# Low halves of two small tensors made by POOL in place, query packs issued high parts first

## The chip, the cores and the metric

The kernel runs on one core of a Trainium2 chip. The metric is device time in microseconds (us) of one execution. TensorE (PE) multiplies, ScalarE (ACT) and VectorE (DVE) read and write both memories, GpSimd (POOL) works on SBUF alone, and SyncE (SP) issues every DMA, one after the other, on one queue.

## The reference

```python
# x: (2, 2048, 576), context: (2, 128, 576), 16 heads of 36 channels
enc, vip = ctx[:, :128 - 136], ctx[:, 128 - 136:]   # 120 text keys, 8 vip keys
q  = heads(x @ Wq.T)
k, v   = heads(enc @ Wk.T), heads(enc @ Wv.T)
kv, vv = heads(vip @ Wk_vip.T), heads(vip @ Wv_vip.T)
out     = merge(softmax(q @ k.T / 6) @ v)
vip_out = merge(softmax(q @ kv.T / 6) @ vv)
return out @ Wo.T + vip_out @ Wo_vip.T + x
```

The sequence end is taken as (128 - 136), so the text keys are the first 120 of each batch and the vip keys the last 8.

## The kernel before, in words

Tokens go in **units** of 256 tokens of one batch, 16 units in all: eight steps `j` of two batches `b`. The middle six steps are one loop that each engine runs by itself; the engines meet only at semaphores. Products are made precise by splitting an operand into a high part (rounded, fp32r) and a low part (the rest), and by two or three matmuls in place of one.

While unit u is at its scores and values, every engine also works on the queries of unit u+1 and on the output projection of unit u-1 (`last_unit`). The order on each engine is written out by hand in `unit`. PE's order in a unit, which the text below follows:

- `queries` 0 of u+1; `scores` 0 and 1 of u (they need all query packs and the maxima, `packed` and `max_in`); `queries` 1 and 2; `scores` 2; `values` 0; `guide` 0 (a first pass of scores, of which DVE takes the row maxima); `values` 1; `spread` 0 and 1 of u-1 (a matmul that copies the inverse of each softmax sum to the rows of its head); `scores` 3; `guide` 1; `queries` 3; `guide` 2; `values` 2; `spread` 2; then the rest of the queries, scores, guides and values, with the output projection of u-1 between them, and `turn_max` of u+1 near the end.
- SP's order: load of x, load of the residual, three small query packs (`pack_last`), heads 0, six large query packs (`pack`), two DMAs of the maxima (`bring_max`), heads 1, vip 0, heads 2, sums, vip 1, heads 3, tails, store.

The result of attention stands in `o_raw` with 36 channels on 36 partitions. SP brings it over to `o_all`, where channels and heads lie as the output projection needs them: channels 0 to 31 by `bring_heads`, channels 32 to 35 of all 16 heads by `bring_tails` (4 partitions, 64 rows of 1 KB), all counted by the semaphore `repacked`. Once `repacked` is full, DVE multiplies `o_all` by the spread inverses (`normalise`), ACT takes the high part (`high_heads`, `ot_hi`), POOL the low part (`low_heads`, `ot_lo`). ACT's `keep` 0 of the next unit overwrites `o_raw` and so waits for the same full count; after it ACT goes on to the exponentials of pair 3.

The tails' chunk `ot_hi[:, FULL]` is half full of data: partitions 0 to 63 hold the high part and 64 to 127 the low part, so that one matmul does both. Before, DVE makes that low part (`low_tails`, L1125) from partitions 0 to 63 and writes it to 64 to 127. In the same way `r_pair` holds the high part of the inverse sums on partitions 0 to 31 and the low part on 32 to 63, which DVE makes (`low_inverse`, L1108) after ACT's copy (L947).

Of the kernel before, what the change touches and what calls it, by code (L numbers as in the profile page):

```python
# [71 lines left out]
def build(nc, dram, out):  # L72
# [39 lines left out]
    with ExitStack() as ctx:  # L112
# [67 lines left out]
        def st(name, shape, dt=F32):  # L180
# [19 lines left out]
         kvip_ps, kvip_raw, kvip_turned, kraw_rdy, khi_rdy, klo_rdy, marks_rdy, pick_rdy, kpacked, kdiag0_rdy, kdiag1_rdy,  # L200
         kraw_zero, pair_zero, tail_zero, v_ps, vhi_rdy, vlo_rdy, vvip_ps, vvip_raw, vvip_turned, vv_rdy, diag_rdy, vw_ps,
         vwhi_rdy, vwlo_rdy, wqhi_rdy, wqlo_rdy, wohi_rdy, wolo_rdy, wqlo_last) = (
            sem(n) for n in ("ld_ident", "ld_wkv", "ld_wv", "ld_wvv", "ld_wov", "ld_wo", "ld_wq", "ld_small",
                             "vst_zero", "vst_const", "ktext_ps", "ktext_rdy", "kvip_ps", "kvip_raw", "kvip_turned",
                             "kraw_rdy", "khi_rdy", "klo_rdy", "marks_rdy", "pick_rdy", "kpacked", "kdiag0_rdy",
                             "kdiag1_rdy", "kraw_zero", "pair_zero", "tail_zero", "v_ps", "vhi_rdy", "vlo_rdy", "vvip_ps",
                             "vvip_raw", "vvip_turned", "vv_rdy", "diag_rdy", "vw_ps", "vwhi_rdy", "vwlo_rdy",
# [44 lines left out]
        XPARTS = 3  # L252
        REPACKS = 16 * (FULL + 1 + BATCHES)
        x_src = dram["xt"]
# [37 lines left out]
        def _(sp):  # L292
# [16 lines left out]

            def pack(j, b, a):  # L310

                u = BATCHES * j + b
                if a == 0:
                    sp.wait_ge(qhi_rdy, CHUNKS * (u + 1))
                    sp.wait_ge(qlo_rdy, CHUNKS * (u + 1))
                high, low = (words(q[a * HD:(a + 1) * HD]).rearrange("p c n -> p (c n)") for q in (q_hi, q_lo))
                heads = slice(a * CHUNKS, (a + 1) * CHUNKS)
                sp.dma_start(words(q_pack[0:LOROW, b, heads, :]).rearrange("p h n -> p (h n)"),  # L318
                             high[:, None, :].to_broadcast([HD, PAIRED, CHUNKS * TOK])).then_inc(packed[b], 16)
                sp.dma_start(words(q_pack[LOROW:MAXROW, b, heads, :]).rearrange("p h n -> p (h n)"), low).then_inc(packed[b], 16)  # L320

# [50 lines left out]
            def unit(j, b, last):  # L372
                u = BATCHES * j + b
                nj, nb = next_unit(j, b)
                more = not (last and b == 1)
                if not last:
                    sp.wait_ge(xlo_rdy, XPARTS * (u + 2))
                    load_x(j + 1, b)
                if has_last(j, b):
                    load_residual(*last_unit(j, b))  # L380
                if more:
                    pack_last(nj, nb)
                bring_heads(j, b, 0)
                if more:
                    for a in range(PARTS):
                        pack(nj, nb, a)
# [53 lines left out]
            pack_last(0, 0)  # L440
            for part in range(PARTS):
                pack(0, 0, part)
            bring_max(0, 0)
# [19 lines left out]
        def _(pe):  # L463
# [139 lines left out]
            def unit(j, b, last):  # L603
# [187 lines left out]
        def _(pool):  # L791
# [20 lines left out]
            def low_heads(j, b, i):  # L812
# [41 lines left out]
            def unit(j, b, last):  # L854
# [15 lines left out]
                second_weights(0)  # L870
                low_probs(j, b, 1)
                second_weights(1)
                low_probs(j, b, 2)
# [5 lines left out]
                low_probs(j, b, 4)  # L879
                last_low(2)  # L880
                second_weights(4)
                next_split(0)
# [9 lines left out]
            steps(pool, step)  # L892
            for i in range(TURNS):
                low_heads(*END, i)


        @block.scalar
        def _(act):
# [164 lines left out]
        def _(dve):  # L1063
# [33 lines left out]
            def invert(j, b):  # L1097

                u = BATCHES * j + b
                dve.wait_ge(sums_in, 16 * (u + 1))  # L1100
                reach(dve, rhi_rdy, u)
                nc.vector.reciprocal(r_inv, r_sum).then_inc(recip_rdy, 1)

            def low_inverse(j, b):

                u = BATCHES * j + b
                dve.wait_ge(rhi_rdy, u + 1)
                nc.vector.tensor_tensor(r_pair[2 * HEADS:4 * HEADS], r_inv, r_pair[0:2 * HEADS], ALU.subtract).then_inc(rlo_rdy, 1)  # L1108

            def normalise(j, b, i, end=False):  # L1110
# [3 lines left out]
                if i == 0:  # L1114
                    dve.wait_ge(repacked, REPACKS * (u + 1))
                    if isinstance(u, int) and u == 0:
                        dve.wait_ge(tail_zero, 1)
# [3 lines left out]
            def low_tails(j, b):  # L1121

                u = BATCHES * j + b
                dve.wait_ge(othi_rdy, TURNS * (u + 1))
                nc.vector.tensor_tensor(ot_hi[REST:P, FULL], o_all[0:REST, FULL], ot_hi[0:REST, FULL], ALU.subtract).then_inc(tail_rdy, 1)  # L1125

# [9 lines left out]
            def unit(j, b, last):  # L1136
# [26 lines left out]
                next_queries(1)  # L1163
                if before:
                    low_inverse(*last_unit(j, b))
                next_queries(2)
# [12 lines left out]
                next_maximum(4, 5)  # L1179
                if before:  # L1180
                    low_tails(*last_unit(j, b))
                next_maximum(6)
# [88 lines left out]

            nc.vector.memset(o_all[REST:P, FULL], 0.0).then_inc(tail_zero, 1)

            def step(j, last):
# [3 lines left out]
            invert(*END)  # L1278
            low_inverse(*END)
            for i in range(TURNS):  # L1280
                normalise(*END, i, end=True)
            low_tails(*END)
            for t in range(BLK):
# [70 lines left out]
```

## Time and profile before

| | |
|---|---|
| median of 3 runs | 538.02 us (537.18 to 542.36) |
| the profiled execution | 542.71 us, its span 540.9 us |
| PE busy | 497.8 us, 92% of the span |
| DVE, POOL, ACT busy | 348.5, 293.1, 291.4 us |
| PE's clock over the span | 0.959 of full |
| DMA moved | 83.64 MB, mean 155 GB/s |

The profiled execution is 4.7 us above the median, near the slowest of the three runs. Times within a timeline count from the start of the span. "L1119" is line 1119 of the kernel. A timeline row gives start, duration, engine, line, operation, output and inputs, and in brackets the idle time ahead of it and what ended that. SPq rows are the time in which SP's queue issues a DMA, not the transfer.

### The profile page before, as it was taken

To read this page: it belongs to the slowest core of one execution; us is meant where nothing else is said; L and a number is where in the kernel's file an instruction comes from. 1 tells how busy PE (TensorE), PEld (TensorE's weight loads), DVE (VectorE), ACT (ScalarE), POOL (GpSimd) and SP (SyncE) were. 2 spreads that over 40 slices of the span, in tenths; PEclk is the share of its full clock that TensorE was granted. 3 is DMA by queue.
4 is the path that set the end of the run, shared out by engine and by line. 5 is a ranking of instruction groups with operands and counts; after the bars stand their busy time and mean duration, and the time that the engine had idled before them with its cause. 6 is when DMAs were issued, how large, how long until landed. Compare 5 with 4: busy or idle time off the path is not lost.

```text
span 540.9 us, 10946 instructions
## 1 busy us (share of the span) xinstructions
PE 497.8 (92%) x3460; PEld 456.8 (84%) x3460; DVE 348.5 (64%) x739; ACT 291.4 (54%) x585; POOL 293.1 (54%) x253
## 2 busy tenths in 40 slices
PE   6899497979999999999999999999999999997867
PEld 5485385869999999999999999999999999996857
DVE  0445155664868777777777686868595959595551
ACT  0321165572838475756566565747484838473730
POOL 2353254492747566564747383929292938372711
PEclk9989898789999999999999999999999999999788
DMA  8954665434556555656565655565655555645332
GB/s 252 321 165 122 199 174 146 123 87 97 164 153 171 151 172 150 175 139 185 138 176 150 167 153 153 161 159 148 158 160 152 165 153 161 162 115 159 90 81 83
DMA packets 36611, 83.64 MB, mean 155 GB/s; under 512 B 4795, under 2 KB 20779, under 8 KB 36591
## 3 DMA queue, kind: packets, MB, share of 16 engines
q1 hardware_dynamic: 36591, 83.39, 56.3%
q8 instruction: 11, 0.18, 0.1%
q14 instruction: 9, 0.07, 0.0%
HBM read 30.68 MB, written 9.44 MB: 74 GB/s over the span
## 4 chain that ended last, share of the span: by engine, by line
PE 65%; DMA 11%; SPq 10%; DVE 4%; POOL 4%; ACT 3%; issue 3%; DVEq 0%; ACTq 0%; POOLq 0%
PE o_bank L599 21%; PE q_bank L487 20%; PE v_bank L545 9%; DMA q_pack<-rows 5%; PE s_bank L533 5%; PE q_bank L506 5%; DMA raw_q<-in_wq 2%; DVE o_raw L1094 2%; SPq L318 2%; DMA o_all<-o_raw 2%; PE o_bank L560 2%; PE o_bank L749 2%; POOL p_lo L810 1%; POOL wo_lo L825 1%; DMA q_pack<-q_lo 1%
## 5 line engine op out<-in xcount | busy, mean ns | idle before, releaser
L810 POOL TENSOR_TENSOR p_lo<-p_raw,p_hi 128x512 fp32r<-128x512 f32 x128 | 167.0, 1310 | 184.9 <-ACT p_hi L929 180.9
L487 PE MATMUL q_bank<-x_hi,wq_hi 128*117 128x256 f32 (+1 forms) x400 | 116.3, 293 | 2.2 <-DVE wq_lo L1221 1.9
L1094 DVE TENSOR_TENSOR o_raw<-v_bank,o_raw 36x512 f32<-36x512 f32 x128 | 87.4, 693 | 39.3 <-ACT o_raw L938 36.8
L487 PE MATMUL q_bank<-x_hi,wq_lo 128*117 128x256 f32 (+1 forms) x400 | 111.4, 287 | 0.0
L938 ACT COPY o_raw<-v_bank 46x512 f32<-46x512 f32 x128 | 72.6, 580 | 65.5 <-PE v_bank L545 65.3
L1081 DVE TENSOR_REDUCE neg_max<-q_bank 128x3 f32<-128x360 f32 (+1 forms) x160 | 88.9, 555 | 15.9 <-PE q_bank L506 9.5
L599 PE MATMUL o_bank<-wo_hi,ot_hi 128*128 128x288 f32 x310 | 95.3, 308 | 3.5 <-POOL ot_lo L818 2.2
L487 PE MATMUL q_bank<-x_lo,wq_hi 128*117 128x256 f32 (+1 forms) x320 | 91.8, 287 | 0.0
L599 PE MATMUL o_bank<-wo_lo,ot_hi 128*128 128x288 f32 x310 | 91.1, 300 | 0.0
L928 ACT ACTIVATE p_raw<-s_bank 128x512 f32<-128x512 f32 x128 | 76.7, 600 | 19.8 <-PE s_bank L533 12.8
L545 PE MATMUL v_bank<-p_hi,v_st 128*100 128x256 f32 x256 | 69.7, 294 | 11.1 <-DVE o_raw L1094 6.0
L487 PEld LDWEIGHTS q_bank<-x_hi,wq_hi 128*117 128x117 f32 (+1 forms) x400 | 73.4, 184 | 5.7 <-issue 3.7
L929 ACT ACTIVATE p_hi<-s_bank 128x512 fp32r<-128x512 f32 x128 | 76.1, 594 | 0.0
L599 PE MATMUL o_bank<-wo_hi,ot_lo 128*128 128x288 f32 x248 | 74.7, 301 | 0.0
L487 PEld LDWEIGHTS q_bank<-x_hi,wq_lo 128*117 128x117 f32 (+1 forms) x400 | 73.5, 184 | 0.0
L914 ACT CAST q_hi<-q_bank 117x256 fp32r<-117x256 f32 (+1 forms) x80 | 30.4, 380 | 75.8 <-PE q_bank L487 67.0
L1068 DVE TENSOR_TENSOR q_lo<-q_bank,q_hi 117x256 fp32r<-117x256 f32 (+1 forms) x80 | 34.0, 425 | 55.7 <-ACT q_hi L914 54.8
L545 PE MATMUL v_bank<-p_lo,v_st 128*100 128x256 f32 x256 | 67.1, 284 | 0.0
L599 PEld LDWEIGHTS o_bank<-wo_hi,ot_hi 128*128 128x128 f32 x310 | 59.9, 193 | 4.2 <-issue 2.4
L533 PE MATMUL s_bank<-q_pack,k_pack 112*128 112x256 f32 x256 | 51.4, 293 | 11.5 <-DMA q_pack<-rows 9.2
L506 PE MATMUL q_bank<-k_diag,q_hi 117*128 117x384 f32 (+1 forms) x160 | 60.7, 384 | 1.3 <-DVE q_lo L1068 0.3
L599 PEld LDWEIGHTS o_bank<-wo_lo,ot_hi 128*128 128x128 f32 x310 | 59.9, 193 | 0.0
(110 smaller groups left out, 870.3 us busy)
## 6 DMA issues: line engine op xcount, KB each, us to landing
q_pack<-q_hi SPq DMA_DIRECT2D x48, 360.0 KB
x_raw<-in_xt SPq DMA_DIRECT2D x16, 640.0 KB, 6.8
resid<-in_x SPq DMA_DIRECT2D x16, 576.0 KB, 3.9
q_pack<-q_lo SPq DMA_DIRECT2D x48, 180.0 KB
out<-resid SPq DMA_DIRECT2D x15, 576.0 KB, 5.6
o_all<-o_raw SPq DMA_DIRECT2D x64, 128.0 KB
o_all<-o_raw SPq DMA_DIRECT2D x48, 64.0 KB
raw_a<-in_wk SPq DMA_DIRECT2D x4, 288.0 KB, 4.1
```

What stands on the lines that cost most here:

```text
L487: mm = pe.matmul(bank[0:m, 0:TOK], w[0:k, kk, at:at + m], x[0:k, kk, :], start=(n == 0), stop=(n == len(terms) - 1))
L506: mm = pe.matmul(bank[:, 0:PARTS * KEYS], q_hi[0:SIZES[c], slot(c), t * P:(t + 1) * P], k_diag[0:SIZES[c], b, slot(c), :, :], start=True, ...
L533: mm = pe.matmul(s_bank[k % 2][:, a, :], k_pack[:, at, b, :], q_pack[0:QROWS, b, at, :], start=True, stop=True)
L545: mm = pe.matmul(v_bank[k % 2][0:VC, a, :], v_st[:, b, h, :], p[:, k % RING, a, :], start=(p is p_hi), stop=(p is p_lo))
L599: mm = pe.matmul(out_bank[t, end][n][:, 0:HALF], o, w, start=(i == 0), stop=(i == len(terms) - 1))
L810: nc.gpsimd.tensor_tensor(p_lo[:, k % RING], p_raw[:, k % RING], p_hi[:, k % RING], ALU.subtract).then_inc(plo_rdy, 1)
L928: nc.scalar.activation(p_raw[:, k % RING], s_bank[k % 2][:], ACT.Exp, scale=SCALE)
L929: nc.scalar.activation(p_hi[:, k % RING], s_bank[k % 2][:], ACT.Exp, scale=SCALE).then_inc(phi_rdy, 1)
L938: nc.scalar.copy(o_raw[:, 2 * k:2 * k + 2, :], v_bank[k % 2][0:KEPT]).then_inc(kept, 1)
L1068: nc.vector.tensor_tensor(q_lo[0:SIZES[c], slot(c), :], q_bank[QUERY_AT[is_first(j, b)][c]][0:SIZES[c], 0:TOK], q_hi[0:SIZES[c], slot(c), ...
L1081: nc.vector.reduce_max(neg_max[:, t, 0, to], bank[:, :, 0:ENC], AX.X, negate=True)
L1094: nc.vector.tensor_tensor(o_raw[0:HD, 2 * k:2 * k + 2, :], v_bank[k % 2][LO_AT:VC], o_raw[0:HD, 2 * k:2 * k + 2, :], ALU.add).then_inc(add ...
```

## The change

Three things are edited.

1. The low part of the inverse sums goes from DVE to POOL. POOL reads and writes the same partitions 32 to 63: ACT copies the high part twice (to 0 to 31 and to 32 to 63), the places of sums and inverses in `rows` are exchanged, and POOL subtracts in place, between its second and third `low_probs`. It waits there for its own earlier work, for ACT, and for its own result.
2. The low part of the tails goes from DVE to POOL, in place on partitions 64 to 127. For that `bring_tails` issues a second DMA of the same 64 rows to the upper half, the full count of `repacked` grows by 16, and the matrix `pick` spreads the inverses to the upper half as well. POOL does it behind the last `low_heads`.
3. `pack` issues the three high packs first, on a wait for the high parts alone, and then the three low packs. In the last unit `spread` 2 stands ahead of `values` 2 on PE.

```diff
-        r_inv, r_sum = rows[0:32], rows[32:64]
+        r_sum, r_inv = rows[0:32], rows[32:64]
...
-        REPACKS = 16 * (FULL + 1 + BATCHES)
+        REPACKS = 16 * (FULL + 2 + BATCHES)
...
-            def pack(j, b, a):
-                u = BATCHES * j + b
-                if a == 0:
-                    sp.wait_ge(qhi_rdy, CHUNKS * (u + 1))
-                    sp.wait_ge(qlo_rdy, CHUNKS * (u + 1))
...
+            def pack(j, b):
+                u = BATCHES * j + b
+                for part, done, rows_in, copies in ((q_hi, qhi_rdy, slice(0, LOROW), PAIRED), (q_lo, qlo_rdy, slice(LOROW, MAXROW), 1)):
+                    sp.wait_ge(done, CHUNKS * (u + 1))
+                    for a in range(PARTS):
...
             def bring_tails(j, b):
-                reach(sp, tail_rdy, BATCHES * j + b)
-                sp.dma_start(o_all[0:REST, FULL, :], o_raw[32:HD, :, :]).then_inc(repacked, 16)
+                u = BATCHES * j + b
+                sp.wait_ge(add_rdy, PAIRS * (u + 1))
+                reach(sp, tail_rdy, u)
+                for half in range(2):
+                    sp.dma_start(o_all[half * REST:(half + 1) * REST, FULL, :], o_raw[32:HD, :, :]).then_inc(repacked, 16)
...
+                    last_spread(2)
                     values(j, b, 2)
-                    last_spread(2)
...
+            def low_inverse(j, b):
+                pool.wait_ge(rhi_rdy, BATCHES * j + b + 1)
+                part = r_pair[2 * HEADS:4 * HEADS]
+                nc.gpsimd.tensor_tensor(part, r_inv, part, ALU.subtract).then_inc(rlo_rdy, 1)
+                pool.wait_ge(rlo_rdy, BATCHES * j + b + 1)
+            def low_tails(j, b):
+                u = BATCHES * j + b
+                pool.wait_ge(otlo_rdy[2], u + 1)
+                part = ot_hi[REST:P, FULL]
+                nc.gpsimd.tensor_tensor(part, o_all[REST:P, FULL], part, ALU.subtract).then_inc(tail_rdy, 1)
+                pool.wait_ge(tail_rdy, u + 1)
...
-                nc.scalar.copy(r_pair[0:2 * HEADS], r_inv).then_inc(rhi_rdy, 1)
+                nc.scalar.copy(r_pair[0:2 * HEADS], r_inv)
+                nc.scalar.copy(r_pair[2 * HEADS:4 * HEADS], r_inv).then_inc(rhi_rdy, 1)
...
-                nc.vector.tensor_tensor(r_pair[2 * HEADS:4 * HEADS], r_inv, r_pair[0:2 * HEADS], ALU.subtract).then_inc(rlo_rdy, 1)
...
-                nc.vector.tensor_tensor(ot_hi[REST:P, FULL], o_all[0:REST, FULL], ot_hi[0:REST, FULL], ALU.subtract).then_inc(tail_rdy, 1)
```

SP's queue from the large query packs of one unit to its store, in the first step. `q_hi` and `q_lo` are the high and low query parts, the last `o_all` rows ahead of `out` the tails. Before:

```order
L318 DMA q_pack<-q_hi 72x1x1280
L320 DMA q_pack<-q_lo 36x1280
L318 DMA q_pack<-q_hi 72x1x1280
L320 DMA q_pack<-q_lo 36x1280
L318 DMA q_pack<-q_hi 72x1x1280
L320 DMA q_pack<-q_lo 36x1280
...
L356 DMA o_all<-o_raw 64x1x256
L343 DMA o_all<-o_raw 128x1x256
L348 DMA o_all<-o_raw 64x1x256
L370 DMA out<-resid 128x1152
```

And now:

```order
L320 DMA q_pack<-q_hi 72x1x1280 x3
L320 DMA q_pack<-q_lo 36x1280 x3
L326 DMA q_pack<-rows 2x16x256
...
L359 DMA o_all<-o_raw 64x1x256
L343 DMA o_all<-o_raw 128x1x256
L351 DMA o_all<-o_raw 64x1x256 x2
L373 DMA out<-resid 128x1152
```

The packs are grouped, and one more DMA of 64 rows stands between the last heads and the store.

POOL's instructions in the loop, from its second `low_probs` on. Before:

```order
L810 TENSOR_TENSOR p_lo<-p_raw,p_hi 128x512 [waits phi_rdy]
L809 REGISTER_ALU
L810 TENSOR_TENSOR p_lo<-p_raw,p_hi 128x512 [waits phi_rdy]
...
L820 TENSOR_TENSOR ot_lo<-o_all,ot_hi 128x256 [waits othi_rdy]
L796 ISA
L799 TENSOR_TENSOR x_lo<-x_raw,x_hi 128x512 [waits xhi_rdy]
```

And now:

```order
L811 TENSOR_TENSOR p_lo<-p_raw,p_hi 128x512 [waits phi_rdy]
L825 ISA [waits plo_rdy]
L827 TENSOR_TENSOR r_pair<-rows,r_pair 32x256 [waits rhi_rdy]
L810 REGISTER_ALU [waits rlo_rdy]
L811 TENSOR_TENSOR p_lo<-p_raw,p_hi 128x512 [waits phi_rdy]
...
L821 TENSOR_TENSOR ot_lo<-o_all,ot_hi 128x256 [waits othi_rdy]
L835 TENSOR_TENSOR ot_hi<-o_all,ot_hi 64x256 [waits otlo_rdy2]
L797 ISA [waits tail_rdy]
L800 TENSOR_TENSOR x_lo<-x_raw,x_hi 128x512 [waits xhi_rdy]
```

Each of the two moved subtractions stands behind a wait for POOL's own instruction ahead of it, and the instruction after it waits for the result.

## Rows read from the trace of the kernel before

**Rows 1.** Busy time over the repeating middle: stretch, engines, PE's clock, DMA share, GB/s

```profile
124.50:493.00 368.50, 360.82 (x2728) 345.09 (x2727) 273.76 (x581) 226.69 (x459) 217.41 (x180) 1.00 0.57 155
```

**Rows 2.** Timeline of PE in one middle unit

```profile
302.24 0.74 PE L533 MATMUL s_bank<-q_pack,k_pack 112*128 112x256 f32 x4 [0.33 <-DMA q_pack<-rows]
...
307.43 0.64 PE L560 MATMUL o_bank<-r_pair,pick 128*128 128x256 f32 x4
...
310.09 0.44 PE L506 MATMUL q_bank<-k_diag,q_hi 117*128 117x384 f32 x1
```

**Rows 3.** Timeline of DVE in the same unit

```profile
305.92 0.92 DVE L1108 TENSOR_TENSOR r_pair<-rows,r_pair 32x256 fp32r<-32x256 f32 x1
...
307.97 0.69 DVE L1119 TENSOR_TENSOR o_all<-o_bank,o_all 128x512 f32<-128x512 f32 x1
308.69 0.69 DVE L1094 TENSOR_TENSOR o_raw<-v_bank,o_raw 36x512 f32<-36x512 f32 x1
...
309.86 0.17 DVE L1082 TENSOR_REDUCE neg_max<-q_bank 128x3 f32<-128x24 f32 x1
```

**Rows 4.** Timeline of ACT in the same unit

```profile
305.48 0.41 ACT L947 CAST r_pair<-rows 32x256 fp32r<-32x256 f32 x1 [0.29 <-DVE rows L1102]
306.27 0.37 ACT L914 CAST q_hi<-q_bank 117x256 fp32r<-117x256 f32 x1 [0.38 <-PE q_bank L487]
...
308.02 0.57 ACT L938 COPY o_raw<-v_bank 46x512 f32<-46x512 f32 x1
```

**Rows 5.** Timeline of SP's queue in the same unit, tails and packs

```profile
302.22 0.66 SPq L348 DMA_DIRECT2D o_all<-o_raw  x1
...
314.91 0.85 SPq L318 DMA_DIRECT2D q_pack<-q_hi  x1
...
316.63 2.92 SPq L318 DMA_DIRECT2D q_pack<-q_hi  x1
```

**Rows 6.** Timelines of SP's queue and DVE at the kernel's end

```profile
520.07 0.65 SPq L348 DMA_DIRECT2D o_all<-o_raw  x1
...
523.36 0.41 DVE L1108 TENSOR_TENSOR r_pair<-rows,r_pair 32x256 fp32r<-32x256 f32 x1 [0.47 <-ACT r_pair L947]
...
524.82 1.29 DVE L1119 TENSOR_TENSOR o_all<-q_bank,o_all 128x512 f32<-128x512 f32 x2 [1.04 <-DMA o_all<-o_raw]
```

**Rows 7.** All DMA packets from 522.5 to 523.0 us

```profile
DMA packets 46, 0.17 MB, mean 338 GB/s; under 512 B 0, under 2 KB 12, under 8 KB 46
```

**Rows 8.** Timelines of SP's queue and DVE in the first and last of fourteen units

```profile
133.85 0.67 SPq L348 DMA_DIRECT2D o_all<-o_raw  x1
...
140.32 0.69 DVE L1119 TENSOR_TENSOR o_all<-o_bank,o_all 128x512 f32<-128x512 f32 x1
...
497.42 0.76 SPq L348 DMA_DIRECT2D o_all<-o_raw  x1
...
502.46 0.69 DVE L1119 TENSOR_TENSOR o_all<-o_bank,o_all 128x512 f32<-128x512 f32 x1 [1.43 <-PE o_bank L560]
```

**Rows 9.** Timeline of POOL in a middle unit

```profile
304.02 2.54 POOL L810 TENSOR_TENSOR p_lo<-p_raw,p_hi 128x512 fp32r<-128x512 f32 x2 [8.82 <-ACT p_hi L929]
...
320.96 0.73 POOL L802 TENSOR_TENSOR x_hi<-x_raw,x_hi 64x256 fp32r<-64x256 f32 x1
321.85 1.28 POOL L810 TENSOR_TENSOR p_lo<-p_raw,p_hi 128x512 fp32r<-128x512 f32 x1 [0.16 <-POOL x_hi L802]
```

**Rows 10.** The chain that ended last, second unit: start, us, what

```profile
101.89 1.30 POOL p_lo L810
...
117.25 1.37 POOL wo_lo L825
...
118.66 2.53 PE o_bank L599 x9
```

**Rows 11.** Busy time in two stretches of the last unit, columns as above

```profile
504.00:507.00 3.00, 1.73 (x12) 1.53 (x13) 1.99 (x3) 3.00 (x7) 2.52 (x3) 0.95 0.60 195
507.00:510.00 3.00, 3.00 (x15) 3.00 (x15) 2.04 (x3) 2.36 (x5) 3.00 (x3) 0.50 0.22 45
```

More of the change, by code:

```diff
@@ L200, in build @@
          kvip_ps, kvip_raw, kvip_turned, kraw_rdy, khi_rdy, klo_rdy, marks_rdy, pick_rdy, kpacked, kdiag0_rdy, kdiag1_rdy,
-         kraw_zero, pair_zero, tail_zero, v_ps, vhi_rdy, vlo_rdy, vvip_ps, vvip_raw, vvip_turned, vv_rdy, diag_rdy, vw_ps,
+         kraw_zero, pair_zero, v_ps, vhi_rdy, vlo_rdy, vvip_ps, vvip_raw, vvip_turned, vv_rdy, diag_rdy, vw_ps,
          vwhi_rdy, vwlo_rdy, wqhi_rdy, wqlo_rdy, wohi_rdy, wolo_rdy, wqlo_last) = (
@@ L205, in build @@
                              "kraw_rdy", "khi_rdy", "klo_rdy", "marks_rdy", "pick_rdy", "kpacked", "kdiag0_rdy",
-                             "kdiag1_rdy", "kraw_zero", "pair_zero", "tail_zero", "v_ps", "vhi_rdy", "vlo_rdy", "vvip_ps",
+                             "kdiag1_rdy", "kraw_zero", "pair_zero", "v_ps", "vhi_rdy", "vlo_rdy", "vvip_ps",
                              "vvip_raw", "vvip_turned", "vv_rdy", "diag_rdy", "vw_ps", "vwhi_rdy", "vwlo_rdy",
@@ L308, in pack_last @@
                                  words(src[PARTS * HD:PARTS * HD + LASTR, 1:CHUNKS, :])).then_inc(last_packed[b], 16)
-            def pack(j, b, a):
+            def pack(j, b):
                 u = BATCHES * j + b
-                if a == 0:
-                    sp.wait_ge(qhi_rdy, CHUNKS * (u + 1))
-                    sp.wait_ge(qlo_rdy, CHUNKS * (u + 1))
[L316 to L320, printed above, removed]
+                for part, done, rows_in, copies in ((q_hi, qhi_rdy, slice(0, LOROW), PAIRED), (q_lo, qlo_rdy, slice(LOROW, MAXROW), 1)):
+                    sp.wait_ge(done, CHUNKS * (u + 1))
+                    for a in range(PARTS):
+                        src = words(part[a * HD:(a + 1) * HD]).rearrange("p c n -> p (c n)")
+                        if copies > 1:
+                            src = src[:, None, :].to_broadcast([HD, copies, CHUNKS * TOK])
+                        heads = slice(a * CHUNKS, (a + 1) * CHUNKS)
+                        sp.dma_start(words(q_pack[rows_in, b, heads, :]).rearrange("p h n -> p (h n)"), src).then_inc(packed[b], 16)
             def bring_max(j, b):
@@ L384, in unit @@
                 if more:
-                    for a in range(PARTS):
-                        pack(nj, nb, a)
+                    pack(nj, nb)
                     bring_max(nj, nb)
@@ L440, in _ @@
             pack_last(0, 0)
-            for part in range(PARTS):
-                pack(0, 0, part)
+            pack(0, 0)
             bring_max(0, 0)
@@ L871, in unit @@
                 low_probs(j, b, 1)
+                if before:
+                    pool.wait_ge(plo_rdy, PAIRS * (BATCHES * j + b) + 2)
+                    low_inverse(*last_unit(j, b))
                 second_weights(1)
@@ L880, in unit @@
                 last_low(2)
+                if before:
+                    low_tails(*last_unit(j, b))
                 second_weights(4)
@@ L892, in _ @@
             steps(pool, step)
+            pool.wait_ge(plo_rdy, PAIRS * (BATCHES * STEPS))
+            low_inverse(*END)
             for i in range(TURNS):
                 low_heads(*END, i)
+            low_tails(*END)
         @block.scalar
@@ L1100, in invert @@
                 dve.wait_ge(sums_in, 16 * (u + 1))
-                reach(dve, rhi_rdy, u)
+                reach(dve, rlo_rdy, u)
                 nc.vector.reciprocal(r_inv, r_sum).then_inc(recip_rdy, 1)
-            def low_inverse(j, b):
-                u = BATCHES * j + b
-                dve.wait_ge(rhi_rdy, u + 1)
-                nc.vector.tensor_tensor(r_pair[2 * HEADS:4 * HEADS], r_inv, r_pair[0:2 * HEADS], ALU.subtract).then_inc(rlo_rdy, 1)
             def normalise(j, b, i, end=False):
@@ L1115, in normalise @@
                     dve.wait_ge(repacked, REPACKS * (u + 1))
-                    if isinstance(u, int) and u == 0:
-                        dve.wait_ge(tail_zero, 1)
                 part = o_all[:, 2 * i:2 * i + 2]
                 nc.vector.tensor_tensor(part, sel_bank[end][i].rearrange("p (c n) -> p c n", n=TOK), part, ALU.mult).then_inc(mult_rdy, 1)
-            def low_tails(j, b):
-                u = BATCHES * j + b
-                dve.wait_ge(othi_rdy, TURNS * (u + 1))
-                nc.vector.tensor_tensor(ot_hi[REST:P, FULL], o_all[0:REST, FULL], ot_hi[0:REST, FULL], ALU.subtract).then_inc(tail_rdy, 1)
             def output(j, b, t, n, end=False):
@@ L1163, in unit @@
                 next_queries(1)
-                if before:
-                    low_inverse(*last_unit(j, b))
                 next_queries(2)
@@ L1179, in unit @@
                 next_maximum(4, 5)
-                if before:
-                    low_tails(*last_unit(j, b))
                 next_maximum(6)
@@ L1270, in _ @@
             nc.vector.tensor_copy(vv_t[0:REST, FULL], v_flat[0][0:REST, n:n + BATCHES * VIP].rearrange("p (b k) -> p b k", b=BATCHES)).then_inc(vv_rdy, 1)
-            nc.vector.memset(o_all[REST:P, FULL], 0.0).then_inc(tail_zero, 1)
             def step(j, last):
@@ L1322 @@
             elif i == D // P:
-                row = p % HEADS if p < HEADS * (hd - 32) else None
+                row = p % HEADS
             else:
@@ L1326 @@
                 row = HEADS + half * (HEADS // 2) + p % (HEADS // 2)
-            if row is not None:
-                pick[row, i, p] = pick[2 * HEADS + row, i, p] = 1
+            pick[row, i, p] = pick[2 * HEADS + row, i, p] = 1
     v_const = np.zeros((keys, LO_AT - hd), np.float32)
```

2 lines of the change are left out of this document (removed).

## The prediction, made before the changed kernel had run

> **What bounds the kernel now.** I read the busy times by stretch first, then one middle unit engine by engine, then the kernel's end. In the repeating middle, 368.5 us long, PE is busy 360.8 us at full clock, DVE 273.8 and POOL 217.4 [rows 1], so all that any edit can give back there is 7.7 us, while every stall that is put in front of PE costs its full length. Nothing that takes work off DVE helps by itself: the question is which wait of PE ends later or earlier. The unit shown has one wait left at its start, 0.33 us for the maxima [rows 2], and after that PE runs without a gap worth naming up to `guide` 2 at 310.09 us.
>
> That matmul is the one to watch. It waits for the second row maximum, which DVE ends at 309.86 + 0.17 = 310.03 us, 0.06 us ahead [rows 3]. In front of this maximum DVE has, back to back, `normalise` 0 at 307.97, the addition for `values` 0 at 308.69, and then the two parts of the maximum. So DVE's `normalise` 0 has no room behind it: what delays it delays PE, nearly one for one. ACT's `keep` 0 at 308.02 us [rows 4] has the addition right behind it. Both wait for the full count of `repacked`, and the tails' DMA is the last to fill it.
>
> **The second tails DMA.** How much room does that count have? At the end of the kernel DVE really waits for it: the tails' issue starts at 520.07 and `normalise` starts at 524.82, with the DMA named as what ended 1.04 us of idling [rows 6]. So 4.75 us pass from issue to use. In the unit shown the issue is at 302.22 [rows 5] and the use at 307.97 [rows 3], 5.75 us apart, which leaves 1.00 us. From the third unit to the last, fourteen in all, the distance is 6.47 us in the first and 5.04 in the last [rows 8], 5.56 in the mean. The room is 5.56 - 4.75 = 0.81 us.
>
> Now a second DMA of the same 64 rows of 1 KB comes behind the first, with the same four source partitions. Its price lies between its issue alone, 0.65 us [rows 6], if it flows beside the first, and the first one's whole transfer, if it goes behind it. The transfer can be read where nothing else of this size is under way: in half a microsecond 12 packets under 2 KB move, none of them under 512 B [rows 7]; the larger ones belong to the store behind it. At 24 a microsecond 64 rows take 2.7 us, as an estimate; they go this slowly though the queue's other engines have by then gone on to the store, so these rows use only a few of the sixteen. I take 2.3 us, near the upper end, since the first DMA's last rows overlap the second's start a little; the range keeps 0.65 and 2.7.
>
> - Fourteen units with a next unit behind them: 14 x (2.3 - 0.81) = 20.9 us. In the last of them 0.3 us comes back, since the earlier `spread` 2 falls into an idle stretch of PE, whose 1.73 busy of 3 us [rows 11] shows the space: 20.6 us.
> - Kernel's end: no room, 2.3 us. The slower inverse is hidden under it.
> - The first unit is left out: its `normalise` waits for the inverse long after the tails have landed.
>
> The packets' rate is what the choice rests on. The Trainium skill says in "DMA: Bandwidth & Descriptors", section "Why a DMA increments its semaphore by 16 and not by 1", that a hardware-issued DMA runs on the largest number of engines up to 16 that divides the slowest dimension of both sides. By that rule 4 source partitions give 4 engines with 16 rows each, and the second DMA gets the same four; a sum by 16 engines would make it about free. The low packet rate [rows 7] agrees with the four.
>
> **The inverse on POOL.** POOL ends its second `low_probs` at 304.02 + 2.54 = 306.56 us, and ACT's copy ends at 305.89; the second copy adds at most 0.41 us, and ACT was idle for 0.38 us behind it anyway [rows 4, 9]. A subtraction of 256 columns takes POOL 0.73 us and the next instruction starts 0.16 us after it [rows 9], so the low part is there at about 307.4, where DVE had it at 306.84 [rows 3]. PE's `spread` 0 starts at 307.43 [rows 2]. It costs 0 to 0.2 us a unit, and that is inside the wait for `repacked`, so I count nothing. If that wait isn't there, it is up to 14 x 0.1 = 1.4 us.
>
> What DVE gains is idle time. Its own subtraction took 0.92 us beside POOL against 0.41 us at the end with POOL idle [rows 3, 6]. In "SBUF — State Buffer", section "SBUF: two separate sides", the Trainium skill says that a DVE operation with two SBUF inputs and a GpSimd operation lock each other out of a shared port. By that rule the edit removes the lock from the loop; the rows agree, but DVE waits for PE's guide and spread right after, so it is worth nothing to the sum.
>
> **The low tails on POOL.** In the loop they stand ahead of `x_lo` and of pair 5's low part, and push both by about 0.9 us. POOL is idle for 151 of the 368.5 us of the middle [rows 1], though not right there; I take 0 and keep up to 0.3 us a unit, most of which would be made up before its last pair. In the second unit POOL is the chain: from 101.89 to 118.62 us every step is POOL's, then PE starts [rows 10]. Here both subtractions are inserted, each 0.73 + 0.08 to 0.16 us: 1.6 us, fully on the path.
>
> **High packs first.** The waits go apart, but the low part follows the high one by a single DVE subtraction, of the 0.4 us that such a one takes [rows 6], so the start gains next to nothing. The second high pack's issue took 2.92 us where the first took 0.85 [rows 5]: the queue was full. Three large ones in a row can fill it sooner. I count 0, between -0.5 us a unit (PE's wait for the maxima gone, which are issued behind the packs: 0.33 us in the unit shown, and 7.7 us over 13 units is 0.6) and +1.0 us (one more such stall passed on to the maxima).
>
> **Sum.** 20.6 + 2.3 + 1.6 = 24.5 us. On the profiled execution that is 542.7 + 24.5 = 567 us. This execution is 4.7 us above the median, for no reason that the change touches, so I predict 538.0 + 24.5 = 562.5 us.
>
> **Rivals.**
>
> *The second DMA is hidden.* If it costs only its issue, 0.65 us is less than the room of 0.81 and the loop is as it was. What is left is 1.6 us in the second unit, 0.7 at the end, and 0 to 1.4 of the inverse: 540.3 to 541.7 us, no change. Against it speaks that the rows were slow with idle engines beside them.
>
> *The change wins.* The low packs, now last and smaller, leave the maxima less to wait behind, and PE's wait at `scores` 0 goes: 13 x 0.5 = 6.5 us off, and the second DMA hidden. 538.0 + 2.3 - 6.5 = 533.8 us. It turns faster only if the tails cost under 0.81 + 0.3 us; even all of the middle's idle time, 7.7 us, with 2.3 us of costs gives 532.6 us, just 1%.
>
> *Full queue in the packs.* If a third high pack stalls the queue for the maxima by 1.0 us, PE gets it in each of 14 units at `scores` 0, apart from the other wait: 562.5 + 14 = 576 us.
>
> *The clock falls.* In the last unit, PE was busy 1.73 of 3 us, and the next 3 us ran at 0.50 of the clock [rows 11], the lower level of 1.2 GHz. A stall of 1.5 us in an otherwise full unit is milder, but near. Half clock over 3 us costs 1.5 us of matmuls; in every second unit that is 6 x 1.5 = 9 us: 571 us.
>
> **How the numbers follow.** The forecast, tails DMA on the path with nothing else, 552 to 570 us: 0.57. Packs' stall or clock on top of it, 570 to 590: 0.20. Second DMA hidden or nearly, 536 to 543: 0.13. Between, 543 to 552 (a transfer of about 1.3 us): 0.06. The change wins, under 532.6: 0.04. The range that holds 8 in 10 goes from 540 to 580. A measurement of this kernel tells about 1% from no change, 5.4 us; so faster 0.04, same 0.14, slower 0.82.
>
> **What would show it.** In the trace after: DVE's `normalise` 0 idle by 1 to 2 us with the DMA into `o_all` as releaser, the same on ACT's `keep` 0, and a gap on PE ahead of `guide` 2 in every loop unit. In the second unit the chain on POOL is 1.6 us longer. At the end some 7 us from the first tails' issue to `normalise`. I am wrong if `normalise` 0 still starts with PE's spread as releaser, or if the gap sits at `scores` 0, ahead of the maxima.

## The result, and the profile after

The changed kernel takes 562.03 us in the median of 4 runs (558.33 to 564.71); the kernel before, beside it on the same chip, 538.37 us (537.18 to 542.36). The ratio is 1.043, 95% interval 1.037 to 1.049: slower by some 23 us. The profiled execution took 564.71 us, its span 562.9. Executions of a kernel fall into a fast and a slow state: all ratios below are of fast ones, the medians of all, and only the profile of `packs_inverse` is of a slow one.

The middle comes first. Two window rows of the changed kernel: the stretch that answers to [rows 1], and ten units, from the end of one unit's `turn_max` on PE to the same point ten units later. Columns as in [rows 1].

```profile
123.89:509.42 385.53, 364.55 (x2728) 346.64 (x2727) 258.47 (x555) 235.36 (x472) 233.67 (x207) 1.00 0.57 150
...
155.80:446.93 291.13, 275.17 (x2062) 260.91 (x2062) 195.70 (x420) 180.15 (x360) 180.85 (x161) 1.00 0.58 154
```

And the same ten units of the kernel before:

```profile
155.09:434.19 279.10, 273.07 (x2062) 260.78 (x2062) 207.11 (x440) 173.41 (x350) 168.92 (x141) 1.00 0.59 159
```

A unit takes 29.11 us in place of 27.91, 1.20 us more, while DVE works 11.4 us less over the ten. PE does the same 2062 matmuls; its idle time went from 6.0 to 16.0 us, and its busy time up by 2.1. This length of ten units is the measure that I use below. What lies ahead of the third unit is a poor one: in two profiled executions of the changed kernel that unit's `turn_max` came at 127.1 and at 119.6 us, with the ten units 291.1 and 291.9 us long.

What PE idles for stands in the waits. Columns: engine, tile and line, releaser, total us, times, longest.

```profile
DVE o_all L1136 <- DMA o_all<-o_raw: 31.5, 15, 4.9
...
ACT o_raw L962 <- DMA o_all<-o_raw: 17.4, 12, 2.1
PE q_bank L507 <- DVE neg_max L1107: 16.5, 14, 2.0
```

Before, `normalise` waited for PE's spread; now it waits 15 times for the DMA into `o_all`, `keep` 0 does too, and PE has a wait for the row maxima, 14 times. One middle unit shows how they hang together; its rows answer to [rows 2 to 5].

```profile
337.44 1.33 SPq L351 DMA_DIRECT2D o_all<-o_raw  x2
...
341.11 0.41 ACT L972 CAST r_pair<-rows 32x256 fp32r<-32x256 f32 x1
...
341.98 0.73 POOL L827 TENSOR_TENSOR r_pair<-rows,r_pair 32x256 fp32r<-32x256 f32 x1
...
342.83 0.74 PE L561 MATMUL o_bank<-r_pair,pick 128*128 128x256 f32 x4
...
344.93 0.69 DVE L1136 TENSOR_TENSOR o_all<-o_bank,o_all 128x512 f32<-128x512 f32 x1 [1.81 <-DMA o_all<-o_raw]
345.00 0.58 ACT L962 COPY o_raw<-v_bank 46x512 f32<-46x512 f32 x1 [1.54 <-DMA o_all<-o_raw]
...
345.65 0.69 DVE L1119 TENSOR_TENSOR o_raw<-v_bank,o_raw 36x512 f32<-36x512 f32 x1
...
346.83 0.17 DVE L1107 TENSOR_REDUCE neg_max<-q_bank 128x3 f32<-128x24 f32 x1
...
347.06 0.44 PE L507 MATMUL q_bank<-k_diag,q_hi 117*128 117x384 f32 x1 [1.41 <-DVE neg_max L1107]
```

Read it from the bottom, where TENSOR_REDUCE is the last part of a row maximum. PE idles 1.41 us ahead of `guide` 2; DVE ends the maximum at 347.00, right ahead of it, and has worked without a gap since 344.93, where the DMA released it. The first tails issue is at 337.44, 7.49 us earlier; in the unit of [rows 3, 5] it was 5.75 us. PE's spread had been ready from about 343.5. So the gap that `normalise` has at its start comes out on PE.

How the tails travel is seen in a stretch in which nothing else moves, 339.6 to 341.2 us:

```profile
DMA packets 46, 0.05 MB, mean 29 GB/s; under 512 B 1, under 2 KB 46, under 8 KB 46
...
q1 hardware_dynamic: 46, 0.05, 21.2%
```

46 packets in 1.6 us, 29 a microsecond, at 21% of what sixteen engines have, with the larger packets of the store and of x not yet begun. Busy time is that of 3.4 engines of sixteen. Some of the 46 belong to the heads issued just before. Over the next 4 us, from 340 to 344, the store is under way as well:

```profile
DMA packets 209, 0.54 MB, mean 136 GB/s; under 512 B 17, under 2 KB 112, under 8 KB 209
```

That is 112 - 17 = 95 rows of 1 KB, 24 a microsecond, the rate that the first copy had by itself in [rows 7]. So the second copy's rows go at the rate of the first's, and behind them.

The end answers to [rows 6]:

```profile
538.87 1.18 SPq L351 DMA_DIRECT2D o_all<-o_raw  x2
...
542.65 0.72 POOL L827 TENSOR_TENSOR r_pair<-rows,r_pair 32x256 fp32r<-32x256 f32 x1 [7.42 <-ACT r_pair L972]
...
546.30 1.29 DVE L1136 TENSOR_TENSOR o_all<-q_bank,o_all 128x512 f32<-128x512 f32 x2 [4.65 <-DMA o_all<-o_raw]
...
549.21 0.58 PE L600 MATMUL o_bank<-wo_hi,ot_hi 128*128 128x288 f32 x1 [4.14 <-POOL ot_lo L819]
```

From issue to use 7.43 us, where it was 4.75. The inverse on POOL, at 542.65, is done long before and hidden here.

In the second unit POOL is the chain, as in [rows 10]; four of its pieces:

```profile
100.33 1.31 POOL p_lo L811
...
104.34 0.74 POOL r_pair L827
...
116.32 0.73 POOL ot_hi L835
...
118.58 2.53 PE o_bank L600 x9
```

Both inserted subtractions are on it. From its first `low_probs` to PE's start the chain takes 118.58 - 100.33 = 18.25 us, where it took 118.66 - 101.89 = 16.77: 1.5 us more.

Last, SP's queue with the six packs and the maxima, first after, then before:

```profile
322.81 4.35 SPq L320 DMA_DIRECT2D q_pack<-q_hi  x3
327.20 4.10 SPq L320 DMA_DIRECT2D q_pack<-q_lo  x3
331.35 0.72 SPq L326 DMA_DIRECT2D q_pack<-rows  x1
332.12 0.67 SPq L328 DMA_DIRECT2D q_pack<-rows  x1
```

```profile
323.23 1.21 SPq L326 DMA_DIRECT2D q_pack<-rows  x1
324.49 1.25 SPq L328 DMA_DIRECT2D q_pack<-rows  x1
```

From the first large pack to the end of the second maxima DMA 9.98 us, where it was 10.83 (from 314.91, [rows 5], to 325.74). The six packs take a little longer to issue in the new order, 8.5 us in place of 7.7 (314.91 to 322.62), but the wait and the slow issues that stood behind them are gone. All that SP issues behind them goes out earlier.

### The profile page after: what moved, and what is told of

The parts are those of the page before. It is cut to its first block, busy times and chain, and to the rows that moved or that the text cites. A ratio compares the mean times of both kernels' runs of the same rounds, so it can differ in the third digit from the quotient of the medians.

```text
span 562.9 us, 10988 instructions
## 1 busy us (share of the span) xinstructions
PE 502.6 (89%) x3460; PEld 459.4 (82%) x3460; DVE 328.4 (58%) x706; ACT 301.7 (54%) x601; POOL 312.5 (56%) x285
## 4 chain that ended last, share of the span: by engine, by line
SPq 30%; PE 28%; DMA 21%; issue 6%; DVE 6%; ACT 5%; POOL 4%; DVEq 0%; ACTq 0%; POOLq 0%
DMA o_all<-o_raw 18%; PE o_bank L600 11%; SPq L320 10%; PE q_bank L488 5%; PE v_bank L546 4%; SPq L343 4%; SPq L307 3%; SPq L359 3%; DVE o_raw L1119 3%; PE q_bank L507 3%; DMA raw_q<-in_wq 2%; SPq L335 2%; SPq L351 2%; PE s_bank L534 2%; ACT o_raw L962 2%
## 5 line engine op out<-in xcount | busy, mean ns | idle before, releaser
L811 POOL TENSOR_TENSOR p_lo<-p_raw,p_hi 128x512 fp32r<-128x512 f32 x128 | 163.9, 1289 | 181.2 <-ACT p_hi L953 179.0
L488 PEld LDWEIGHTS q_bank<-x_lo,wq_hi 128*117 128x117 f32 (+1 forms) x320 | 59.3, 185 | 0.0
```

The lines of the kernel that those rows point to most:

```text
L488: mm = pe.matmul(bank[0:m, 0:TOK], w[0:k, kk, at:at + m], x[0:k, kk, :], start=(n == 0), stop=(n == len(terms) - 1))
L811: nc.gpsimd.tensor_tensor(p_lo[:, k % RING], p_raw[:, k % RING], p_hi[:, k % RING], ALU.subtract).then_inc(plo_rdy, 1)
```

## The experiments

My theory after the result: the loss is the second copy's rows behind the first's on few engines, which fills `repacked` late; high packs first give part of it back. Rivals: an additional DMA costs as such; the loss is POOL's new work; the packs do nothing.

| kernel | us, median | before beside it | ratio, 95% interval | ten units, us |
|---|---|---|---|---|
| second_copy | 578.77 | 541.39 | 1.074, 1.066 to 1.082 | 305.6 |
| wide_copy | 543.84 | 541.39 | 1.005, 1.001 to 1.010 | 281.8 |
| packs | 534.77 | 541.39 | 0.988, 0.980 to 0.996 | 274.9 |
| inverse | 548.55 | 541.39 | 1.014, 1.005 to 1.023 | 282.1 |
| packs_tails | 558.85 | 544.38 | 1.026, 1.022 to 1.030 | 289.4 |
| packs_inverse | 536.48 | 544.38 | 0.981, 0.976 to 0.986 | 277.5 |
| early_halves | 553.47 | 544.38 | 1.016, 1.007 to 1.025 | 287.7 |
| packs_halves | 532.39 | 544.38 | 0.980, 0.973 to 0.987 | 274.2 |
| changed_again | 559.88 | 540.73 | 1.037, 1.032 to 1.042 | 291.9 |
| packs_second | 559.54 | 540.73 | 1.033, 1.026 to 1.040 | 291.4 |
| early_behind_sums | 548.78 | 540.73 | 1.017, 1.012 to 1.022 | 284.2 |
| packs_again | 531.88 | 540.73 | 0.987, 0.982 to 0.993 | 274.6 |
| before | 538.4 to 544.4 | | | 279.1 |
| changed | 562.03 | 538.37 | 1.043, 1.037 to 1.049 | 291.1 |

The last column is from one profiled execution each. The kernel before had medians of 538.4, 541.4, 544.4 and 540.7 us in the four comparisons, so ratios are compared within one of them, and between them only by the ten units. Two executions of the changed kernel differ by 0.8 us in their ten units, two of the packs by 0.3, so a difference of 1 or 2 us between single executions shows little.

**One part at a time.** First the second copy alone, with the low parts still made on DVE from the lower half (the zeros that DVE had written once to the upper half go, as the copy fills it):

```diff
-        REPACKS = 16 * (FULL + 1 + BATCHES)
+        REPACKS = 16 * (FULL + 2 + BATCHES)
...
-                sp.dma_start(o_all[0:REST, FULL, :], o_raw[32:HD, :, :]).then_inc(repacked, 16)
+                for half in range(2):
+                    sp.dma_start(o_all[half * REST:(half + 1) * REST, FULL, :], o_raw[32:HD, :, :]).then_inc(repacked, 16)
```

> The kernel before with the second DMA of the tails alone, counted in repacked; DVE still makes both low parts, and nothing reads the second copy's half. If the second DMA is what costs: in the changed kernel it took 546.30 - 538.87 = 7.43 us from the tails' issue to DVE's normalise at the end, 2.68 us more than before, so 14 x (2.68 - 0.81) + 2.7 = 29 us over before, ratio 1.054. If POOL's two subtractions are what costs (rival): no change, ratio 1.00.

It costs more than the whole change: 1.074, where 1.054 was expected, and 26.5 us in ten units. Its row of waits for `guide` 2, and of its timeline the first of those waits:

```profile
PE q_bank L507 <- DVE neg_max L1083: 26.3, 14, 3.0
```

```profile
170.39 0.44 PE L507 MATMUL q_bank<-k_diag,q_hi 117*128 117x384 f32 x1 [2.98 <-DVE neg_max L1083]
```

The windows ahead of and behind it, and the ten units:

```profile
171.10:174.40 3.30, 3.30 (x17) 3.30 (x16) 2.78 (x7) 2.63 (x6) 3.30 (x4) 0.50 0.70 208
160.00:171.00 11.00, 8.02 (x67) 7.79 (x66) 6.57 (x12) 6.87 (x16) 4.86 (x4) 1.00 0.55 143
```

```profile
152.48:458.05 305.57, 280.36 (x2062) 268.82 (x2062) 207.59 (x440) 174.03 (x350) 168.64 (x141) 0.97 0.55 147
```

Right after the 2.98 us gap the granted clock is 0.50 for 3.4 us, the level of 1.2 GHz. Within the ten units that came six times, and PE's busy time for the same work is 7.3 us longer than before. So a part of the loss, 0.7 of 2.6 us a unit, is the clock that follows the wait. I had left it out. In the changed kernel, whose gaps are mostly 1.0 to 1.6 us, the loop has one such fall, behind a gap of 2.01 us.

Then a DMA of as many rows, counted the same way, but read from 16 partitions into a spare tile:

```diff
+        spare = sb("spare", [64, TOK])
...
                 sp.dma_start(o_all[0:REST, FULL, :], o_raw[32:HD, :, :]).then_inc(repacked, 16)
+                sp.dma_start(spare[:], o_raw[0:16, 0:4, :]).then_inc(repacked, 16)
```

> The kernel before with one more DMA of 64 rows of 1 KB in the same place, counted in repacked, but read from 16 source partitions (4 heads of channels 0 to 15) into 64 spare ones that nothing reads. If the price is that the rows stand behind the first tails DMA on its few engines: little, at most its issue of 0.65 us beyond the room of 0.81, so 0 to 3 us, ratio 1.000 to 1.006. If any further DMA in the count costs about 2.7 us (rival): like second_copy, ratio 1.05.

1.005: near nothing. Its ten units, and its row of waits for `guide` 2, 4.7 us where the second copy had 26.3:

```profile
148.66:430.44 281.78, 272.89 (x2062) 260.70 (x2062) 205.60 (x440) 173.52 (x350) 168.68 (x141) 1.00 0.60 160
```

```profile
PE q_bank L508 <- DVE neg_max L1084: 4.7, 8, 1.1
```

From the first tails issue to the full count there are 4.91 us in the mean of eleven units before, 5.62 with this DMA, and 7.52 with the second copy from 4 partitions. An additional 64 rows cost 0.71 us, about what an issue takes, or 2.61 us, by the partitions that they are read from. That settles the first rival: not the number of DMAs, nor of rows. The rule of the Trainium skill that the prediction drew on ("DMA: Bandwidth & Descriptors", "Why a DMA increments its semaphore by 16 and not by 1") has four engines for the one and sixteen for the other; by that rule, the trace agrees, also with the 3.4 busy engines above. The wide copy differs in its destination and in which partitions it reads as well. The destination isn't it, since the first copy, to the lower half, goes at the same 24 rows a microsecond as the second; a copy from four other partitions was not run.

High packs first alone (the `pack` function of the change, nothing else):

```diff
-                    for a in range(PARTS):
-                        pack(nj, nb, a)
+                    pack(nj, nb)
```

> The kernel before with the high packs first, nothing else. In the changed kernel PE no longer waits for the maxima at scores 0 and the two DMAs of the maxima are issued in 0.72 and 0.67 us in place of 1.21 and 1.25. If that comes from the order of the packs: 13 x 0.4 to 0.5 us less, about -5 to -6 us, ratio 0.990. If it comes from the later unit, that is from the other stall (rival): no change, ratio 1.000 within 0.002.

0.988, and a second time:

> High packs first alone, a second time, on the chip of these runs. If ratios hold across chips: 0.988, 0.982 to 0.994. If it comes out at 0.981, the kernels with the split tails (0.980) and with the inverse on GpSimd (0.981) had nothing over it. 27.5 us a unit in either case.

0.987, ten units 274.9 and 274.6 us against 279.1. This edit is a gain. In its trace the maxima issues take 0.72 and 0.67 us again, `scores` 0 starts 0.4 us earlier after `turn_max` (7.02 us after it in the mean of eleven units, before 7.41; its wait goes from 0.29 to 0.02), and the tails go out 0.9 us earlier (6.66 us after `turn_max`, before 7.59). As the count had room here already, the gain of 0.42 us a unit is about the 0.4 us by which `scores` 0 starts earlier. Ten units of it:

```profile
152.65:427.59 274.94, 271.49 (x2062) 260.63 (x2062) 208.37 (x440) 172.76 (x350) 168.73 (x141) 1.00 0.60 161
```

The inverse alone, taken out of DVE's `unit` and put into POOL's, with ACT's second copy:

```diff
-                if before:
-                    low_inverse(*last_unit(j, b))
...
+                if before:
+                    pool.wait_ge(plo_rdy, PAIRS * (BATCHES * j + b) + 2)
+                    low_inverse(*last_unit(j, b))
```

> The kernel before with the low part of the inverse sums on POOL, nothing else. If it is on PE's path by little: 14 x 0 to 0.1 us, 0.85 us in the second unit's chain of POOL and 0.65 us at the end, so +1.5 to +3 us, ratio 1.003 to 1.006. If the freed DVE and port matter (rival): a gain of up to 14 x 0.2 us, ratio 0.995.

1.014 where at most 1.006 was expected, with a wide interval; its ten units are 3.0 us longer, 0.30 a unit, or 0.8% over 14. In its trace:

```profile
309.83 0.73 POOL L826 TENSOR_TENSOR r_pair<-rows,r_pair 32x256 fp32r<-32x256 f32 x1 [0.18 <-POOL p_lo L810]
...
310.70 0.74 PE L560 MATMUL o_bank<-r_pair,pick 128*128 128x256 f32 x4
...
311.33 0.69 DVE L1126 TENSOR_TENSOR o_all<-o_bank,o_all 128x512 f32<-128x512 f32 x1 [0.42 <-PE o_bank L560]
```

POOL first ends its `low_probs`, makes the low part, PE's spread starts 0.14 us after it, and DVE waits for the spread. The work left the engine that had time (DVE, 207 of 279 us busy) for one whose result PE was waiting for.

**Put together.** The packs and the second copy, without POOL:

> The kernel before with high packs first and the second tails copy, nothing on GpSimd. Alone the copy cost 7.4% (2.65 us a unit, 0.85 of it in five short falls of the clock, the rest its wait). Theory (high packs first let the tails go out 0.9 us earlier in the unit, which takes that much off the wait and with it the clock's falls): 29.0 us a unit as in the changed kernel, 1.035 of before, 1.025 to 1.045. Rival (the copy's 7.4% stays and only the packs' own 1.2% comes off): 1.062.

1.033, the same as the changed kernel beside it:

> The changed kernel itself, a second time, beside the other three on one chip, since the median of the kernel before was 538.4, 541.4 and 544.4 us on three chips. If ratios hold across chips: 1.043, 1.037 to 1.049, and 29.1 us a unit. If the chip of the last runs favoured the late-tails kernels, all of them come out near 1.03: then the changed kernel with the inverse back on VectorE (1.026 there) is no faster than the changed kernel.

1.037, interval 1.032 to 1.042. So the packs take far more off the second copy than their own 1.2%: from 305.6 to 291.4 us in ten units. The tails go out 0.7 us earlier, the gaps ahead of `guide` 2 shrink from a mean of 2.0 us to one of 1.3, and one fall of the clock is left of six, where the ten units' granted clock is 0.99 in place of 0.97:

```profile
152.42:443.86 291.44, 274.02 (x2062) 262.07 (x2062) 207.53 (x440) 174.03 (x350) 168.53 (x141) 0.99 0.59 154
```

And POOL's two operations add nothing that can be seen once the tails are late: without them 291.4 us in ten units, with them 291.1 and 291.9. The inverse by itself was asked for with the inverse put back on DVE in the changed kernel, low tails left on POOL:

> The changed kernel with the low part of the inverse sums back on VectorE; second tails copy, low tails on GpSimd and high packs first stay. Theory (the count of the tails' DMAs ends last, and the inverse lies inside that wait): no better than the changed kernel, 1.04 of before, 1.035 to 1.050, with VectorE's normalise 0 released by the DMA in every loop unit. Rival (costs add up, so the 1.4% that the inverse costs alone comes off): 1.029. From the periods: before 27.91 us a unit, with the inverse alone 28.21, changed 29.11; the theory expects 29.1, the rival 28.8.

Here I expected 1.04 and got 1.026, interval 1.022 to 1.030, which is the rival's number; its ten units, 28.94 us a unit, lie between the 29.1 of the theory and the rival's 28.8:

```profile
154.42:443.82 289.40, 271.78 (x2062) 260.69 (x2062) 205.11 (x430) 173.83 (x350) 173.48 (x151) 1.00 0.59 155
```

`normalise` waits for the DMA as before (27.5 us, 15 times). Against 291.1 and 291.9 us, up to 0.2 us a unit of the inverse's 0.3 may not be inside that wait. But the kernel with nothing on POOL took 291.4 us, if with one fall of the clock, so that this isn't shown. It would be some 3 of 562 us, 0.5%; the rest of the difference between the ratios I can't place. And without the tails edit:

> Before with high packs first and the inverse on GpSimd, a single tails DMA and the low tails on VectorE. Theory (no wait for the tails, so the inverse's 0.30 us a unit shows again, on top of the packs' gain of 0.42): 27.8 us a unit, 0.988 + 14 x 0.30 / 538 + 1.6 / 538 = 0.999 of before, 0.993 to 1.005. Rival (the packs' gain is just what the inverse loses as well, both being the slack at spread 0): 1.014, as the inverse alone. A loss of 4% here would refute the tails as cause.

0.981, where 0.993 to 1.005 was expected, and 277.5 us in ten units, as expected:

```profile
153.26:430.78 277.52, 273.52 (x2062) 260.90 (x2062) 198.76 (x430) 178.37 (x360) 175.89 (x151) 1.00 0.60 160
```

The loss is gone with the second copy, which is the main point. Against the packs alone the ten units are 2.6 us longer, about the price of the inverse as before, at the full clock in both. The ratio doesn't show it, and isn't explained; it was taken on the chip where the kernel before was slowest.

**Can the second copy be kept?** If the cost is rows in line on few engines, half of them may go earlier. Heads 0 to 7 are complete half a unit before, so their tails can be brought right behind vip 0 (the order of the output's weight rows and of `pick`, and the full count, are changed to suit):

```diff
+            def bring_tails(j, b, g):
...
+                sp.wait_ge(add_rdy, PAIRS * u + (g + 1) * PAIRS // 2)
...
+                for half in range(2):
+                    at = half * REST + g * (REST // 2)
+                    sp.dma_start(o_all[at:at + REST // 2, FULL, :], o_raw[32:HD, g * PAIRS:(g + 1) * PAIRS, :]).then_inc(repacked, 16)
...
                 bring_vip(j, b, 0)
+                bring_tails(j, b, 0)
                 bring_heads(j, b, 2)
```

> The changed kernel, with both tails copies split by heads: heads 0 to 7 go to both halves right behind vip 0, so that the last two DMAs bring 32 rows each, 64 in all as before the change. Four issues stand where two stood, two of them earlier. Theory (what costs is the rows that the last copies put behind one another on the few engines of four source partitions): from the last tails' first issue to the full count about 5.0 to 5.5 us in place of 7.4; with 1.3 us more of issuing ahead of it the count is full some 1.0 us earlier than in the changed kernel, 28.1 us a unit, 1.010 of before, 1.000 to 1.022. Rival (the cost is per DMA or lies in GpSimd's low tails): 1.043 or more.

1.016, and 287.7 us for ten units, where I had expected 281. By the ratio more than half of the loss goes, but by the ten units less than a third (291.1 or 291.9 to 287.7, with 279.1 before), and these are the measure between chips. The count is full early, as foreseen: in the unit at 359 us it is so 4.7 us after the last tails' first issue, and `normalise` doesn't wait for it any more. But another wait came:

```profile
PE o_bank L564 <- POOL r_pair L830: 7.8, 14, 1.7
```

```profile
360.09 1.74 DVE L1130 RECIPROCAL rows<-rows 32x256 f32<-32x256 f32 x1 [1.56 <-DMA rows<-o_raw]
...
362.84 0.72 POOL L830 TENSOR_TENSOR r_pair<-rows,r_pair 32x256 fp32r<-32x256 f32 x1 [1.16 <-ACT r_pair L975]
...
363.70 0.74 PE L564 MATMUL o_bank<-r_pair,pick 128*128 128x256 f32 x4 [0.46 <-POOL r_pair L830]
```

The two early issues stand ahead of the sums' DMA on SP's queue, the sums come later, and so does each link behind them: reciprocal, ACT's two copies, POOL's low part, PE's spread. So they were moved behind the sums:

```diff
-                bring_tails(j, b, 0)
                 bring_heads(j, b, 2)
                 bring_sums(j, b)
+                bring_tails(j, b, 0)
```

> The changed kernel with the early halves of the tails issued behind the sums in place of ahead of them. With them ahead, the count was full 4.7 us after the last tails' first issue in place of 7.4, but the sums landed later and TensorE waited 14 times, 7.8 us in all, for GpSimd's low inverse at spread 0: 28.77 us a unit. Theory: that wait goes and nothing takes its place, 28.0 us a unit, 1.003 of before, 0.995 to 1.010. Rival (the last tails now wait behind two more issues and rows, the count is late again): 28.7 or more, 1.015 to 1.02.

284.2 us in ten units, 3.5 less; but 1.017 against the 1.003 expected. The wait for the inverse is gone from the loop, and the one for the count is back, as the rival had it, at 0.6 us a time:

```profile
PE q_bank L510 <- DVE neg_max L1110: 6.9, 12, 1.6
...
PE q_bank L564 <- POOL r_pair L830: 4.0, 1, 4.0
```

In both kernels with early halves the count is full some 13.4 us after `turn_max` (350.40 to 363.84 and 321.98 to 335.36), against 14.3 in the changed kernel and 11.6 with the packs alone: the late tails go out 2 us later than the changed kernel's, behind two more issues, and that eats most of the 2.6 to 2.8 us that their shorter transfer gives. With the inverse out of the way this is what ends last. Its ratio is no better than that of the halves ahead of the sums, though by the ten units it is; the two ratios come from two chips, and what sets them apart isn't shown.

Last, the same split without a second copy, on top of high packs first, with nothing on POOL:

> Before with high packs first and its one tails DMA split by heads into an early and a late one; nothing moves to GpSimd. Theory: in the loop the count has room after the packs' gain, so the split gives nothing there, and at the end of the kernel the last 32 rows land about 0.6 us sooner: 0.987 of before, 0.980 to 0.993, the same as high packs first alone or 0.1% better. Rival (the additional issue on SP's queue delays the last tails by 0.65 us and eats the gain): 0.995.

0.980, interval 0.973 to 0.987, the lowest ratio of all, 532.39 against 544.38 us; but the packs alone, the second time, took 531.88 us on another chip, and their interval (0.982 to 0.993) overlaps. Its ten units (274.2 us) are those of the packs alone (274.6, 274.9), and at the end `normalise` is released by PE and no longer by the DMA:

```profile
510.39 1.29 DVE L1122 TENSOR_TENSOR o_all<-q_bank,o_all 128x512 f32<-128x512 f32 x2 [0.60 <-PE q_bank L563]
```

That is worth the 1.0 to 1.3 us of that wait at most, so nearly the whole gain is the packs'. That the split adds anything isn't shown.

## Why the prediction was right, and where its terms were off

Predicted were 562.5 us, measured 562.0. The mechanism and its place were right: tails, `normalise` and `keep` 0, row maximum, `guide` 2. The closeness of the number is partly luck, since two terms were off against each other.

- **Price of the second copy, 2.3 us.** Too small. From issue to full count the mean of eleven units went from 4.91 to 7.36 us, 2.45 more, and at the end from 4.75 to 7.43, 2.68 more. The upper bound of 2.7 us, worked out from the packets' rate in [rows 7], was nearly right as it stood; I took off an overlap of the two copies that hardly exists.
- **Room, 0.81 us.** Right in kind: before, the count was full 0.67 us ahead of `normalise` in the mean.
- **High packs first, 0.** This is the term that failed. Alone it gains 0.42 to 0.45 us a unit, at the edge of my range (-0.5), and by what I had named for that edge: PE's wait for the maxima goes. I looked at the start of the packs and at the queue's fullness, and not at the issues of the maxima, which got shorter, nor at what stands behind them on SP's queue. All of it goes out earlier, the tails among it. In the changed kernel that is 0.7 us off the price: 2.45 - 0.68 - 0.67 = 1.1 us a unit against 1.20 measured and 1.49 predicted.
- **Loop and last unit.** 20.6 us predicted. From the third `turn_max` to the sixteenth 17.0 us were added, from there to the tails' issue at the end 2.4: 19.4 us.
- **End, 2.3 us.** 2.7 us from issue to use, and 0.5 behind it.
- **Second unit, 1.6 us.** Both subtractions are on POOL's chain at 0.73 to 0.74 us each. The chain from its first `low_probs` to PE's start got 1.5 us longer, as foreseen. Whether the whole run grew by as much can't be read: the third `turn_max` came 0.6 us earlier than in the kernel before, and scatters by 7.5 us between two executions of the changed one.
- **Inverse, 0 within 0 to 1.4 us.** Alone it costs 0.30 us a unit, over 14 units 4.2 us, beyond my bound. Whether the wait for the tails hides all of it in the changed kernel, as I had it, stays open: up to 0.2 us a unit may be left, and no comparison is clear of the scatter. That DVE's gain is worthless was right: it is busy 11.4 us less in ten units and idles instead.
- **Low tails, 0 in the loop.** Nothing else was seen: with nothing on POOL the ten units are as long as in the changed kernel.
- **Rivals.** The hidden copy fell with the waits of 31.5 us, the full queue in the packs with maxima issues of 0.7 us. "The change wins" had a true half, the wait at `scores` 0 that goes; what decides, the tails' cost under 1.1 us, wasn't met. The fall of the clock happened once in the loop of the changed kernel, and six times in ten units of the second copy alone, without the packs.

## What to carry to other kernels

Before an operation is moved to another engine "in place", price the copy that this needs: here the DVE work saved was idle time already, and the copy's 64 rows came last on a count that two engines wait for. A small DMA between tiles is to be priced by the source partitions that it reads, from its packet rate with nothing beside it, and one in front of the critical consumer is paid in full beyond its room. When a queue's order is changed, look at everything behind the changed part: what is issued 0.9 us earlier there can be worth more than the waits that the edit was about.

## What the runs showed of the hardware that I had not expected

- 64 rows of 1 KB added behind 64 like them took 2.45 to 2.68 us when read from 4 partitions, and 0.71 us when read from 16.
- The same gap ahead of `guide` 2 costs more the longer it is: at means of 1.25 and 1.33 us, in two executions of the changed kernel, the clock stayed up but for one fall each, and with the second copy alone, at a mean of 2.0 us, it fell to 0.50 for 3.4 us six times in ten units, behind gaps of 1.97 to 2.98 us. The gap doesn't decide it alone: behind one of 1.99 us it didn't fall.
- Six large packs took SP 7.7 us to issue mixed and 8.5 us sorted by size, but the two small DMAs behind them took 1.21 and 1.25 us in the mixed order and 0.72 and 0.67 in the sorted one.
